# Two attention stages rebuilt around 32-row stacks in on-chip memory, with 1024-wide row maxima

**Trace summary.** The page is one execution under the profiler, slowest core; times in us unless marked ns, Lnnn a source line. Parts: engine busy times, 40 slices in busy tenths (PEclk is TensorE's granted clock), DMA queues, the critical chain, the costliest instruction groups (busy, mean ns, idle before and its releaser), DMA issues. The chain is left out here.

```text
span 1553.7 us, 32268 instructions; the slowest of 8 cores (1544.8 to 1553.7 us)
## 1 busy us (share of the span) xinstructions
PE 1298.8 (84%) x12093; PEld 828.8 (53%) x12093; DVE 1207.3 (78%) x1958; ACT 923.5 (59%) x1583; POOL 847.1 (55%) x479
## 2 busy tenths in 40 slices
PE   6087999975789999999999999999999997559954
PEld 4011222223567777777777777777777775214422
DVE  3385777617999999999999999999999993356435
ACT  2114565653667777777777777777777772204612
POOL 0122242016888788878887888788777760000001
PEclk8557899996999999999999999999999998658965
DMA  1322000014245343544454445444543331010000
GB/s 40 95 63 48 2 1 2 1 33 126 69 97 120 90 96 97 121 94 99 96 122 98 98 97 123 97 101 101 123 83 83 83 83 27 14 36 18 3 1 7
DMA packets 250667, 108.38 MB, mean 70 GB/s; under 512 B 230015, under 2 KB 235727, under 8 KB 250098
## 3 DMA queue, kind: packets, MB, share of 16 engines
q1 hardware_dynamic: 250322, 105.73, 29.4%
q0 software_dynamic: 192, 0.59, 0.1%
HBM read 77.55 MB, written 28.13 MB: 68 GB/s over the span
## 5 line engine op out<-in xcount | busy, mean ns | idle before, releaser
L1509 POOL TENSOR_TENSOR lt_rn<-lt_ssg,lt_mhalf 128x16 f32<-128x16 f32 x96 | 279.4, 2911 | 26.3 <-DVE lt_ssg L1609 21.0
L633 DVE TENSOR_REDUCE att_row_max<-att_pM 128x1 f32<-128x512 f32 x352 | 218.7, 661 | 89.1 <-PE att_pM L452 70.5
L1517 POOL TENSOR_TENSOR lw_rot_c<-lw_qn,lt_tab_g 128x1024 f32<-128x1024 f32 x96 | 228.5, 2380 | 83.7 <-DVE lw_qn L1616 71.6
L563 ACT ACTIVATE att_PT<-att_pS 128x1024 f32<-128x1024 f32 (+3 forms) x192 | 167.2, 915 | 112.3 <-PE att_pS L531 83.9
L452 PE MATMUL att_pM<-att_KS,att_QS 75*128 75x512 bf16 x352 | 154.2, 446 | 82.3 <-DMA att_KS<-att_ones_row 37.3
L1616 DVE TENSOR_TENSOR lw_qn<-lt_raw,lt_rn 128x1024 f32<-128x1024 f32 x96 | 190.0, 1979 | 7.7 <-POOL lt_rn L1509 7.7
L1187 PE MATMUL lt_pP<-lw_w_hi,lt_x_hi 128*128 128x512 f32 x288 | 144.6, 502 | 17.3 <-ACT lt_sq L1367 7.5
L452 PEld LDWEIGHTS att_pM<-att_KS,att_QS 75*128 75x128 bf16 x352 | 35.3, 102 | 226.2 <-DVE att_row_max L633 125.9
L1365 ACT ACTIVATE lt_raw<-lt_pP 128x512 f32<-128x512 f32 x192 | 117.2, 611 | 56.7 <-PE lt_pP L1189 52.8
L581 POOL CAST att_shift_parts<-att_shift 16x128 bf16<-16x128 f32 x12 | 3.4, 280 | 269.9 <-DVE att_shift L643 269.9
L1627 DVE TENSOR_TENSOR lt_rot_s<-lw_qn,lt_tab_g 128x512 f32<-128x512 f32 x192 | 147.0, 806 | 0.8
(11 more groups left out here) (281 smaller groups left out, 2747.0 us busy)
## 6 DMA issues: line engine op xcount, KB each, us to landing
lw_v_blk<-lt_v SPq DMA_DIRECT2D x384, 128.0 KB, 4.5
lt_v<-lt_v_sb SPq DMA_DIRECT2D x48, 512.0 KB, 5.4
lw_stage<-l_wqkv SPq DMA_DIRECT2D x30, 256.0 KB
att_QS<-q_parts SPq DMA_DIRECT2D x36, 96.0 KB
lw_w_o<-l_wo SPq DMA_DIRECT2D x6, 512.0 KB, 6.8
att_KS<-k_parts SPq DMA_DIRECT2D x12, 192.0 KB
lw_w<-l_w SPq DMA_DIRECT2D x6, 341.0 KB, 7.0
lw_w<-l_w SPq DMA_DIRECT2D x6, 192.0 KB, 7.2
```

The lines of the kernel that those rows point to most:

```text
L563: act.activation(PT[:, (2 * i + h) % 4, :, c0:CH], pS[h][:, :, c0:CH], ACT.Exp).then_inc(exps, 1)
L633: dve.tensor_reduce(row_max[:, j * QSLOT + qt, kh:kh + 1], pM[at % 2][:, 0:width], AX.X, ALU.max).then_inc(max_read, 1)
L1509: pool.tensor_tensor(rn[:, side], ssg[:, side], mhalf[:, :].to_broadcast([P, LH]), ALU.pow).then_inc(rn_ready, 1)
L1517: pool.tensor_tensor(rot_c[:, side], qn[:, side], bcast_mid(tab_g[:, 0, side, :], LH), ALU.mult).then_inc(rot_c_ready, 1)
```

**Starting point.**

- time, median of 3 runs: 1559.54 us (1557.54 to 1567.33)
- profiled execution, span of its slowest core: 1553.7 us (cores 1544.8 to 1553.7)
- busy share PE, DVE, ACT, POOL: 84%, 78%, 59%, 55%
- 240 to 280 us, within the first attention: PE 39.19, DVE 30.58, ACT 22.00 of 40 us, granted clock 1.00
- 40 to 80 us, loading the stacks: PE 4.79, DVE 13.27, ACT 4.51 of 40 us, granted clock 0.50
- 1360 to 1400 us, start of the second attention: PE 21.73, DVE 21.33, ACT 0.00 of 40 us, granted clock 0.50
- first score matmul of the first search: 74.2 us
- addition of the first attention to the residual ends: 342 us (starts at 341.2)
- first score matmul of the second search: 1374.9 us
- addition of the second attention ends: 1490 us (starts at 1489.2)

**Reference program.**

```python
x = x + L0_attn(_layernorm(x))      # 16 heads of 8, q and k RMS-normalised per head, no mask
x = x + L0_ffn(_layernorm(x))       # six layers of windowed attention and MLP (unchanged here)
x = x + L1_attn(_layernorm(x))      # 16 query heads of 8, one shared key/value head, causal
x = x + L1_ffn(_layernorm(x))       # MLP with FP4 weights and activations (unchanged here)

# L0_attn
q, k, v = jnp.split(x @ Wqkv.T + bqkv, 3, axis=-1)
q, k = _rmsnorm(q, wq), _rmsnorm(k, wk)              # over the 8 features of a head
attn = softmax(einsum('bqhd,bkhd->bhqk', q, k))
z = einsum('bhqk,bkhd->bqhd', attn, v)
return z @ Wo.T + bo

# L1_attn
q  = (x @ Wc_down) @ Wq_up                           # 16 heads of 8
k, v = split((x @ Wc_down) @ Wkv_up)                 # 8 features each, shared by the heads
att = softmax(causal(einsum('bthd,bsd->bhts', q, k) / sqrt(8)))
return einsum('bhts,bsd->bthd', att, v) @ Wc_proj
```

**Modification.** The three-way bf16 split becomes a two-way F32R split (`hi`, `lo`), with three products per head: 24 rows and two for minus the maximum, padded to 32. The four heads of a step then lie at partitions 0, 32, 64 and 96 of one stack. A stack is made by two matmuls with a selection matrix and one ScalarE copy; nothing goes to device memory. A search unit is now one head and 128 queries over all its keys, up to 1024 scores in two PSUM banks, read by one VectorE reduction that writes the negated maximum; both matmuls of a unit are issued together, before the scores of the first and of the third head of a key tile. The maxima are turned by four transposes and added to the stack by VectorE; the mixed values are turned too, divided by their denominators in rows, and turned back in one piece per 512 queries. Exponentials are taken one head (512 wide) at a time from three PSUM buffers. The projections ahead of both attentions are rewritten to match: the centred input comes from one matmul, the inverse deviation from a square root and a reciprocal, and the second attention multiplies its two weight matrices once, instead of making the latent. The weight quantiser beside the first attention does the same work as before.

```diff
@@ -27,8 +27,10 @@
 GRP = 4
 NGRP = HEADS // GRP
 QT = SEQ // P
-PARTS = 3
-STACK = PARTS * PARTS * HD
+STACK = 3 * HD
+SHIFT = 2
+LEAD = 4
+SELS = 6
...
+class Attend:
...
+    def __init__(A, sb, ps, sem, RES, ident, causal):
+        A.causal, A.RES, A.ident = causal, RES, ident
+        A.qblocks, A.kgroups, A.kheads = (1, 1, 1) if causal else (TOK // CH, NGRP, HEADS)
+        A.steps = [(qb, g) for qb in range(A.qblocks) for g in range(NGRP)]
+        A.first_col = [kt // 2 * P if causal else 0 for kt in range(QT)]
+        A.units = [(j, qt, 2 * (qt + 1) * P if causal else SEQ) for qt in range(CH // P) for j in (2, 0, 3, 1)]
+        A.plan()
+        A.QS = sb("QS", [P, NGRP, A.qblocks * CH], F32R)
+        A.KS = sb("KS", [P, A.kgroups, SEQ], F32R)
...
+        A.neg_wide = sb("neg_wide", [P, 2, CH // P, P])
...
+        A.pM = [ps(f"pM{v}", [P, 2, CH]) for v in range(2)]
+        A.pS = [ps(f"pS{v}", [P, CH]) for v in range(3)]
+        A.pZ = ps("pZ", [P, CH])
...
+        for n in range(NS_ + 1):
+            for u in range(NM):
+                add("max" if n < NS_ else "idle", n, u)
+                if n > 0 and u == 2:
+                    add("turn", n - 1)
+                if n > 1 and u == 8:
+                    add("rows", n - 2)
+                if n > 1 and u == 11 and (n - 1) % NGRP == 0:
+                    add("back", (n - 2) // NGRP)
+                if n > 1 and u == 14 and (n - 1) % NGRP == 0:
+                    add("project", (n - 2) // NGRP)
+        for u in range(LEAD):
+            add("rest", NS_, u)
+        add("rows", NS_ - 1)
+        add("back", A.qblocks - 1)
+        add("project", A.qblocks - 1)
+        A.ring_end = at
...
+    def pe_ring(A, pe, stacked, stacks_of):
+        def free(at):
+            if at > 1:
+                pe.wait_ge(A.ring_read, at - 1)
+        for kind, n, u, at in A.ring:
+            if kind == "max":
+                qb, g = A.steps[n]
+                j, qt, width = A.units[u]
+                rows = slice(32 * j, 32 * j + STACK)
+                if u == 0:
+                    pe.wait_ge(stacked, stacks_of(qb, g))
+                free(at)
+                for k in range(A.pieces(u)):
+                    w = min(CH, width - k * CH)
+                    last = k == A.pieces(u) - 1
+                    mm = pe.matmul(A.pM[at % 2][:, k, 0:w], A.QS[rows, g, A.q_cols(qb, qt)],
+                                   A.KS[rows, min(g, A.kgroups - 1), k * CH:k * CH + w], start=True, stop=not (last and A.causal))
+                    if last and A.causal:
+                        mm = pe.matmul(A.pM[at % 2][:, k, w - 2 * P:w], A.ident_b[:, :], A.mask[:, 1], start=False, stop=True)
+                    if last:
+                        mm.then_inc(A.ring_filled, 1)
+                    yield
+            elif kind == "turn":
+                pe.wait_ge(A.neg_ready, n + 1)
+                free(at)
+                for t in range(CH // P):
+                    mm = pe.transpose(A.slot(at)[:, t * P:(t + 1) * P], A.neg_wide[:, n % 2, t], A.ident[:, :])
+                mm.then_inc(A.ring_filled, 1)
...
+    def pe_steps(A, pe, ring):
+        per_tile = sum(A.pieces(u) for u in range(len(A.units))) // QT
+        def beside(k):
+            for _ in range(0 if k % 2 else per_tile * (k + 2) // GRP - per_tile * k // GRP):
+                next(ring, None)
+        for n, (qb, g) in enumerate(A.steps):
+            kg = min(g, A.kgroups - 1)
+            pe.wait_ge(A.ring_read, A.at_of["turn", n, None] + 1)
+            def mix(i):
+                c0 = A.first_col[i]
+                if i == 0:
+                    pe.wait_ge(A.z_copied, n)
+                pe.wait_ge(A.exps, GRP * (n * QT + i + 1))
+                for j in range(GRP):
+                    mm = pe.matmul(A.pZ[32 * j:32 * j + 32, c0:CH], A.VS[:, i, min(g * GRP + j, A.kheads - 1), :],
+                                   A.PT[:, GRP * (i % 2) + j, c0:CH], start=(i == 0), stop=(i == QT - 1))
+                mm.then_inc(A.pv_done, 1)
...
+            for i in range(QT):
+                c0 = A.first_col[i]
+                for h in range(GRP):
+                    beside(h)
+                    s = GRP * (n * QT + i) + h
+                    rows = slice(32 * h, 32 * h + STACK + SHIFT)
+                    if s > 2:
+                        pe.wait_ge(A.exps, s - 2)
+                    mm = pe.matmul(A.pS[s % 3][:, c0:CH], A.KS[rows, kg, i * P:(i + 1) * P],
+                                   A.QS[rows, g, qb * CH + c0:(qb + 1) * CH], start=True, stop=not A.causal)
+                    if A.causal:
+                        mm = pe.matmul(A.pS[s % 3][:, c0:c0 + P], A.ident_b[:, :], A.mask[:, 0, i % 2 * P:(i % 2 + 1) * P],
+                                       start=False, stop=True)
+                    mm.then_inc(A.scores, 1)
+                if i > 0:
+                    mix(i - 1)
+            mix(QT - 1)
...
+        for n in range(len(A.steps)):
+            for i in range(QT):
+                c0 = A.first_col[i]
+                if n * QT + i > 1:
+                    act.wait_ge(A.pv_done, n * QT + i - 1)
+                for h in range(GRP):
+                    s = GRP * (n * QT + i) + h
+                    act.wait_ge(A.scores, s + 1)
+                    act.activation(A.PT[:, GRP * (i % 2) + h, c0:CH], A.pS[s % 3][:, c0:CH], ACT.Exp).then_inc(A.exps, 1)
+                    if n > 0 and i == 0 and h == 1:
+                        copy_mixed(n - 1)
...
+        for kind, n, u, at in A.ring:
+            if kind == "max":
+                j, qt, width = A.units[u]
+                dve.wait_ge(A.ring_filled, at + 1)
+                dve.tensor_reduce(heads[:, n % 2, qt, j, STACK:STACK + 1],
+                                  A.pM[at % 2][:, :, :].rearrange("p k n -> p (k n)")[:, 0:width],
+                                  AX.X, ALU.max, negate=True).then_inc(A.ring_read, 1)
...
+            elif kind == "turn":
+                qb, g = A.steps[n]
+                stack = A.QS[:, g, A.q_cols(qb)]
+                dve.wait_ge(A.ring_filled, at + 1)
+                dve.tensor_tensor(stack, stack, A.slot(at), ALU.add).then_inc(A.ring_read, 1)
...
-                sp.dma_start(v_rows[cols(u), :].rearrange("(t p) f -> p t f", p=P), vn[:, u]).then_inc(v_stored[u], 16)
...
-                sp.dma_start(q_parts[:, u].rearrange("a f n -> f a n"), hml[:, u, :, 0, :]).then_inc(parts_stored[u], 16)
-                sp.dma_start(k_parts[:, :, cols(u)].rearrange("a f n -> f a n"), hml[:, u, :, 1, :]).then_inc(parts_stored[u], 16)
...
+            def stack(x):
+                s, g, u = stacks[x]
+                rows = slice(32 * g, 32 * g + 32)
+                pe.wait_ge(split_lo, halves.index((u, s)) + 1)
+                if x > 3:
+                    pe.wait_ge(stacked, x - 3)
+                pe.matmul(banks[x % 4][:, :], sel[rows, 2 * s], hi[rows, u, s], start=True, stop=False)
+                pe.matmul(banks[x % 4][:, :], sel[rows, 2 * s + 1], lo[rows, u, s], start=False, stop=True).then_inc(stack_ps, 1)
+            ring = A.pe_ring(pe, stacked, stacks_of)
+            for x in range(3):
+                stack(x)
+            pe.wait_ge(qkn_ready, 4)
+            x = 3
+            for u in range(len(A.units) + LEAD):
+                for k in range(A.pieces(u % len(A.units))):
+                    next(ring)
+                if x < len(stacks):
+                    stack(x)
+                    x += 1
+            pe.wait_ge(stacked, len(stacks))
+            pe.wait_ge(v_cleared, 2)
+            pe.wait_ge(wo_loaded, 32)
+            A.pe_steps(pe, ring)
...
+            for x, (s, g, u) in enumerate(stacks):
+                act.wait_ge(stack_ps, x + 1)
+                if s:
+                    act.activation(A.KS[:, g, cols(u)], banks[x % 4][:, :], ACT.Identity, bias=ones_rows[:, :]).then_inc(stacked, 1)
+                else:
+                    act.activation(A.QS[:, g, cols(u)], banks[x % 4][:, :], ACT.Copy).then_inc(stacked, 1)
...
+def multi_query_attention(nc, d, XR, XQ, C):
...
-            sp.dma_start(v_rows.rearrange("(t p) f -> p t f", p=P), vn[:, :, :]).then_inc(stored, 16)
-            sp.wait_ge(lo_ready, 1)
-            sp.dma_start(q_parts[:, 0].rearrange("a f n -> f a n"), q_hml[:, :, :]).then_inc(stored, 16)
-            sp.wait_ge(lo_ready, 2)
-            sp.dma_start(k_parts.rearrange("a f n -> f a n"), k_hml[:, :, :]).then_inc(stored, 16)
...
+    places = (((0, 1), (2,)), ((0, 2), (1,)))
+    for p in range(P):
+        j, f = p % 32 // HD, p % HD
+        for side in range(2):
+            for part in range(2):
+                for third in places[side][part]:
+                    sel[p, 2 * side + part, j, third * HD + f] = 1.0
...
+    ones_rows = np.zeros((GRP, 32), np.float32)
+    ones_rows[:, STACK:STACK + SHIFT] = 1.0
```

(192 more changed lines are left out.)

896 lines of the change are left out of this document (277 added, 619 removed).

**After the run.** Change in run time: +6.6%.

The changed kernel takes 1663.08 us (median of 4 runs, 1661.24 to 1669.07) against 1562.24 us for the kernel before: a ratio of 1.066, with a 95% interval of 1.0622 to 1.0698. About 130 us less were forecast; it takes 101 us more. Where one die was slowed in an execution, that execution is left out in this document.

What follows compares the result with a forecast made beforehand. TensorE set the pace in the first attention; after the change VectorE was to. From 1559.5 us, 84 us less in the first attention and 48 in the second gave 1428 us, likeliest 1432, range 1400 to 1475.

Steps and rivals of the forecast that it cites:

- The sum: Whole kernel: 1559.5 us less 84 in the first attention and 48 in the second gives 1428 us.
- the way to a slower kernel: Both attentions: thinner stacks leave TensorE at its lower clock, a step takes about 41 us, kernel 1620 us; slower 0.03.
- VectorE was to set the pace: First attention's steps: VectorE, not TensorE, becomes the limit; 23 us a step instead of 27.6, saving 37 us.
- the 16.5 forecast: Second attention: each of its four steps goes from about 18.5 to 16.5 us.
- Time up to the first exponential: First attention: first exponential at 68 us instead of 110.5; second: 45 us after layer norm instead of 81.
- A 1024-wide maximum: VectorE in the first attention's steps: about 1.2 us each, 16 making 19.2 us against 21.8.
- Row blocks were expected to overlap: TensorE: scores of heads in different row blocks run at once, at about 2 us a key tile.
- the tails behind the last exponentials: After each attention's last exponential: 5 us less in the first; from 9 to 5 us in the second.
- The fallback without overlap: Both attentions: row blocks do not overlap, steps stay at 28 and 19 us, about 1480 us; chance 20%.
- The forecast of 1432 us: Whole kernel: the time the prediction called likeliest, beside its sum of 1428 us.

**Why the prediction was wrong.**

**The cause.** TensorE ran at about half its clock in both attentions, and that made the kernel slower. The score and search matmuls name 24 or 26 rows of TensorE, and in the two attentions the granted clock was 0.54 and 0.50, at or near the lower level of 1.2 GHz, where the kernel before had 1.00. Two kernels that form the same sums show that the rows are the lever; both use only the first head of each group, so neither computes the attention. With all those matmuls on rows 0 to 25, the kernel took 1726.8 us at a granted clock of 0.52 and 0.50 in the two attentions; with the same matmuls on 128 rows, of which 102 add zero, it took 1484.3 us at 1.00 in both. The changed kernel itself took 1663.1 us. It is not idle time: in the second attention TensorE was busy 160.00 of 160 us at 0.50. The Trainium skill, "TensorE: Matmul & The Clock Gate", "What's actually happening", sets the clock by how busy the PE has been; the case differs if that is read as busy time, and the measurement decides. Nor is it F32R, the operand type of the new stacks, by itself, or the new order with its waits, which stood in the 128-row kernels too; nor work in several row blocks at once, as the clock stayed low without any; nor how many values are not zero, as 128 rows of mostly zeros ran at 1.00. The operand type does take part: with bf16 stacks on the same 24 to 26 rows the clock in the first attention rose to between 0.57 and 0.80, by core.

**The step that failed.** The sum took for granted that TensorE would keep the full clock in the steps of both attentions, and gave no reason. A lower clock stood in the prediction only as the way to a slower kernel, with 1620 us, and slower by over 1% had a chance of 3%. That was the outcome, and its size was too small. It put a step of the first attention at 41 us; it measured 36.0 (287.8 / 8), and 43.7 (349.5 / 8) with the overlap of row blocks taken away. Eight steps at 41 instead of 23 us are 144 of the 192 us between its 1620 and the forecast sum of 1428, which leaves 48 for the four steps of the second attention, or about 28.5 us a step. There a step measured 47.6 us (190.6 / 4) against 18.5 before. That is 117 us, more than the whole loss.

The next step fell with it: VectorE was to set the pace, with 23 us a step. In the changed kernel VectorE idled 35.5 of 80 us for TensorE. At full clock on 128 rows, where no score or search matmul can run beside another, TensorE was still the busiest, 38.57 of 40 us against VectorE's 29.08.

**Why the second attention loses most.** Between any two of its thin matmuls (those on 24 or 26 rows) in different row blocks stands a mask matmul over all 128 rows, and its matmuls start one behind the other. With all thin matmuls in one row block its exponentials took 193.2 us instead of 190.6, so there was next to no overlap to help. The loads of the weights then lie open. Loads from 1420 to 1580 us of the changed kernel (busy us, mean ns, then idle time before):

```profile
L239 PEld LDWEIGHTS att_pS<-att_QS,att_KS 26*128 26x128 f32 x104 | 29.5, 284 | 18.5 <-issue 8.5 <-ACT att_PT L268 3.3
...
L242 PEld LDWEIGHTS att_pS<-att_mask,att_ident_b 128*128 128x128 bf16 x104 | 10.7, 103 | 31.6 <-issue 29.2
```

An F32R load on 26 rows takes 284 ns, a bf16 one on 128 rows 103, and with bf16 stacks a load on the same 26 rows took 98. The Trainium skill, "TensorE: Matmul & The Clock Gate", "Weight-path perf modes — Fast Weight Load (FWL) and DoubleRow", has the fast load only for inputs that are not FP32; with F32R taken as FP32, the rows agree as to which load is the slow one. With bf16 stacks, on a core that stayed at 0.50, the phase of the exponentials fell from 190.6 to 158.9 us. The prediction had no term for these loads. Even at 1.00, with all rows, a step took 21.6 us (86.3 / 4), not the 16.5 forecast and not below the 18.5 of before: the new layout showed no gain in this phase at either clock.

**What held.** Time up to the first exponential was forecast to fall by 42.5 and 36 us in the two attentions; it fell by 40.8 and 35.0. A 1024-wide maximum was put at 1.2 us and took 1221 ns. Row blocks were expected to overlap: two matmuls in different blocks start 10 ns apart, and with all thin matmuls in one block the exponentials of the first attention took 349.5 us instead of 287.8. One small term did not hold: the tails behind the last exponentials were to give 5 and 4 us and gave 0.2 and 2.1.

**The number without the clock.** The fallback without overlap said about 1480 us, and at full rows and full clock the kernel took 1484.3 us. The match is in part luck. The steps were put at 28 and 19 us and measured 26.4 (211.3 / 8) and 21.6, and the first exponential was put at 68 us and came at 81.4: about 13 us too few ahead of the first attention's steps and 10 in the second's stand against 13 too many in the first's. The forecast of 1432 us needs overlap of thin matmuls and the full clock together, and no run had both.

**What stays open.** How the mix of thin and full-row matmuls decides the clock. Adding a 512-column matmul over 128 rows ahead of every search matmul left it at 0.50 to 0.54 on the slowest core, with sparse and with dense weights, and cost 263 and 260 us. bf16 operands on the same 24 to 26 rows let it rise to between 0.57 and 0.80 in the first attention, while in the second it was 0.50 to 0.62 (1420 to 1520 us); why was not found. The kernel before had 75 rows and bf16 operands; no run had a number of rows between 26 and 128 in the new order, so how many rows it takes is open too.

**What to carry to other kernels.**

When a change packs matmuls into fewer rows, price it at TensorE's lower clock as well, with a real chance: here 76 us of saved preparation met steps that were 184 us longer at the lower clock. Read the granted clock beside the busy share in every stage, since an engine that is busy throughout can still run at half speed. A cheap test is to let the same matmuls span all rows with zeros in the rest; here that took 1484.3 us, but with only one head in four. A version that keeps all heads, each head's keys or queries in zeroed full-height stacks, was not tried.

**What the runs showed of the hardware that was not expected.**

- With F32R operands, the granted clock followed the rows that instructions name, not how many of them hold zeros: 0.52 and 0.50 for 24 to 26 rows with TensorE busy 79.82 of 80 and 100.00 of 100 us, 1.00 for 128 rows of which 102 add zero with TensorE busy 38.57 and 39.61 of 40 us.
- With bf16 operands on the same 24 to 26 rows the clock was 0.57 to 0.80 in the first attention and 0.50 to 0.62 in the second, and it differed from core to core.
- Added full-row work, one matmul for each thin search matmul, did not raise it (0.50 to 0.54 on the slowest core), and TensorE busy for all of 160 us did not either.
- Two matmuls on different row blocks start 10 ns apart, also at the lower clock. Where a matmul over all rows stands between them they start one behind the other: putting all thin matmuls in one row block cost 62 us in the first attention and 2.6 in the second.
- A 128-column weight load on 26 rows took 284 ns in F32R and 98 in bf16, both at a granted clock of 0.50.
